# Six local-attention layers on eight cores: the first loads in another order, GpSimd's early work gated, the issue orders placed anew

## What was changed

ScalarE issues the load of the projection weights only once x has landed. The window mask is loaded after the rotary tables, under a semaphore of its own, which VectorE waits for in place of the four loads. GpSimd clears its last two buffers only after both first norms, and makes the low weight halves in three pairs: after both row maxima of the first attention, after the first second norm, and after the other one. On all four compute engines the order of steps inside a cycle is another one, and the lags with it. The last adds and the writing out of each tile (finish) stand one cycle after the tile's feed-forward on TensorE (six before) and in the same cycle on VectorE (nine before). The arithmetic and the counts of the steps are the same.

```diff
--- before.py
+++ after.py
@@ -200,7 +200,7 @@
             one.b_x, one.b_qk, one.b_sc, one.b_pt = ps[4 * r:4 * r + 4]
             sets.append(one)
 
-        names = """x_load id_load cload causal_load mload wload wo_load ffn_load qks_load out_done
+        names = """x_load id_load cload causal_load mask_load mload wload wo_load ffn_load qks_load out_done
             stats a_mean a_squared m_step a_normed a_tr a_trc a_qk a_qkc a_sc a_masked a_max a_exp a_rec
             a_ptr a_ptc a_av a_x1 y_normed y_tr x_first consts pool_zero
             w_hi_ready w_lo_ready tab_ready xs_hi_ready xs_lo_ready
@@ -243,7 +243,6 @@
             sp.dma_start(wqk_t, a["wqk_t"]).then_inc(W.cload, 16)
             sp.dma_start(bqk, a["bqk"]).then_inc(W.cload, 16)
             sp.dma_start(cmask, a["cmask"]).then_inc(W.causal_load, 16)
-            sp.dma_start(wmask_f, a["wmask"]).then_inc(W.mload, 16)
             sp.dma_start(rot[:], a["rot"]).then_inc(W.qks_load, 16)
 
             def load_qks(layer):
@@ -259,6 +258,7 @@
                 sp.dma_start(w2[0:FCH[whole], k, whole], a["w2"][layer, 128 * whole:FF]).then_inc(W.ffn_load, 16)
 
             load_qks(0)
+            sp.dma_start(wmask_f, a["wmask"]).then_inc(W.mask_load, 16)
             sp.dma_start(vecs[:], a["vecs"]).then_inc(W.mload, 16)
             sp.dma_start(centre[:], a["centre"]).then_inc(W.mload, 16)
             sp.dma_start(mean[:], a["mean"]).then_inc(W.mload, 16)
@@ -341,7 +341,7 @@
             first_rows(0)
 
             pe.wait_ge(W.consts, 2)
-            pe.wait_ge(W.mload, 16 * 4)
+            pe.wait_ge(W.mload, 16 * 3)
 
             turns = dict.fromkeys(("q", "p", "k", "v", "o", "hidden", "hidden_1", "hidden_2", "out"), 0)
 
@@ -514,66 +514,67 @@
...
-            for i in range(UNITS + 14):
+            for i in range(UNITS + 11):
...
+                for u in last_units(i, 8):
+                    finish(u)
...
-                for u in last_units(i, 11):
-                    finish(u)
...
@@ -629,7 +630,7 @@
                 normed(r).then_inc(W.a_normed, 1)
             dve.wait_ge(W.id_load, 16)
             v.tensor_copy(ident_b[:], ident[:]).then_inc(W.consts, 1)
-            dve.wait_ge(W.mload, 16 * 4)
+            dve.wait_ge(W.mask_load, 16)
             v.tensor_copy(wmask[:], wmask_f).then_inc(W.consts, 1)
             dve.wait_ge(W.causal_load, 16)
             for r, k_ in enumerate(sets):
@@ -818,69 +819,67 @@
...
-            for i in range(UNITS + 17):
+            for i in range(UNITS + 10):
...
+                for u in last_units(i, 7):
+                    finish(u)
...
-                for u in last_units(i, 14):
-                    finish(u)
...
@@ -890,6 +889,7 @@
             def copy(dst, src):
                 return A(dst, src, ACT.Copy)
 
+            act.wait_ge(W.x_load, 16)
             act.dma_start(raw[:], a["wqkv"][0]).then_inc(W.wload, 16)
 
             def square_sums(k, r):
@@ -1033,46 +1033,48 @@
...
-            for i in range(UNITS + 10):
...
+            for i in range(UNITS + 12):
...
@@ -1083,6 +1085,7 @@
             gp.memset(Y[:, :, 0:1], 0.0).then_inc(W.pool_zero, 1)
             gp.memset(k_t[:], 0.0).then_inc(W.pool_zero, 1)
             gp.memset(vring[0:WIN, 0:CPU, 0, :], 0.0).then_inc(W.pool_zero, 1)
+            pool.wait_ge(W.a_normed, B)
             gp.memset(qbd[:], 0.0).then_inc(W.pool_zero, 1)
             gp.memset(pt[:], 0.0).then_inc(W.pool_zero, 1)
 
@@ -1106,7 +1109,14 @@
                     gp.tensor_tensor(tab[:, layer % 2, k], rot[:, k], scales, ALU.mult).then_inc(W.tab_ready, 1)
 
             tables(0)
-            for c in range(CHUNKS):
+            pool.wait_ge(W.a_max, B)
+            for c in range(2):
+                split_weights(0, c)
+            pool.wait_ge(W.y_normed, 1)
+            for c in range(2, 4):
+                split_weights(0, c)
+            pool.wait_ge(W.y_normed, 2)
+            for c in range(4, CHUNKS):
                 split_weights(0, c)
 
             def add(n, s):
@@ -1138,25 +1148,26 @@
...
```

More of the change, by code:

```diff
@@ L553, in _ @@
                     project_high(CPU * u, 2)
                     project_low(CPU * u, 2)
-                for u in at(i, 1):
+                for u in at(i, 4):
                     project_high(CPU * u, 0)
[L557 to L562, removed]
+                for u in at(i, 7):
+                    variance(u)
@@ L563, in _ @@
+                for u in at(i, 5):
+                    transposes(CPU * u, 0)
+                for u in last_units(i, 8):
+                    finish(u)
+                for u in at(i, 5):
                     project_high(CPU * u + 1, 2)
                     project_low(CPU * u + 1, 2)
-                    scores(CPU * u)
-                for u in at(i, 1):
+                for u in at(i, 4):
+                    project_low(CPU * u, 0)
+                    project_high(CPU * u, 1)
+                for u in at(i, 6):
+                    probs_transposed(CPU * u + 1)
@@ L567, in _ @@
+                for u in at(i, 5):
+                    scores(CPU * u)
+                for u in at(i, 4):
+                    project_low(CPU * u, 1)
+                for u in at(i, 7):
+                    root_rows(u)
+                for u in at(i, 6):
+                    attend(CPU * u + 1)
+                for u in at(i, 5):
+                    transposes(CPU * u + 1, 0)
+                    transposes(CPU * u + 1, 1)
+                for u in at(i, 4):
                     if u == 0:
@@ L568, in _ @@
                         first_rows(1)
-                for u in at(i, 4):
[L570 to L574, removed]
-                for u in last_units(i, 11):
-                    finish(u)
+                for u in at(i, 7):
+                    hidden(u, 0)
+                for u in at(i, 6):
+                    out_projection(u, 0)
+                for u in at(i, 5):
+                    scores(CPU * u + 1)
@@ new lines, in _ @@
+                for u in at(i, 7):
+                    hidden(u, 1)
+                for u in at(i, 4):
+                    project_high(CPU * u + 1, 0)
+                    project_high(CPU * u + 1, 1)
+                    project_low(CPU * u + 1, 0)
+                    project_low(CPU * u + 1, 1)
+                for u in at(i, 7):
+                    hidden(u, 2)
+                for u in at(i, 5):
+                    probs_transposed(CPU * u)
+                for u in at(i, 6):
+                    out_projection(u, 1)
@@ L579, in _ @@
+                for u in at(i, 7):
+                    ffn_out(u)
+                for u in at(i, 4):
+                    transposes(CPU * u, 1)
+                for u in at(i, 5):
+                    attend(CPU * u)
+                for u in at(i, 6):
+                    centred_rows(u)
         @block.vector
@@ L819, in finish @@
                                 ).then_inc(W.fin_add, 1)
-            for i in range(UNITS + 17):
+            for i in range(UNITS + 10):
+                for u in at(i, 7):
+                    gate(u, 0)
+                    gate(u, 1)
+                for u in at(i, 4):
+                    root(CPU * u, 2, 5)
+                    root(CPU * u, 5, 6)
+                    root(CPU * u, 6, 7)
+                    root(CPU * u, 7, ROOT)
+                    rotate_sin(CPU * u + 1, 0)
+                for u in at(i, 7):
+                    gate(u, 2)
+                for u in at(i, 5):
+                    softmax_centre(CPU * u + 1)
+                for u in at(i, 4):
+                    rotate_cos(CPU * u + 1, 0)
+                for u in at(i, 6):
+                    add_attention(u)
+                for u in at(i, 7):
+                    add_ffn(u)
+                for u in at(i, 5):
+                    softmax_total(CPU * u + 1)
+                for u in at(i, 4):
+                    rotate_cos(CPU * u + 1, 1)
+                    rotate_sin(CPU * u + 1, 1)
@@ L822, in _ @@
                 for u in at(i, 3):
+                    split_later_rows(u)
+                for u in at(i, 4):
+                    norms(CPU * u + 1, 1)
                     norms(CPU * u + 1, 0)
-                for u in at(i, 5):
+                for u in at(i, 6):
                     variance(u)
-                for u in at(i, 3, 2):
+                for u in at(i, 4, 2):
                     root(CPU * u + 1, 0, 5)
                     root(CPU * u + 1, 5, ROOT)
-                for u in at(i, 2):
+                for u in at(i, 3):
+                    norms(CPU * u, 0)
@@ L830, in _ @@
+                for u in at(i, 4):
+                    softmax_top(CPU * u)
+                for u in at(i, 6):
+                    normalise(u)
+                for u in at(i, 4):
+                    softmax_centre(CPU * u)
+                for u in at(i, 6):
+                    add_bias(u)
+                for u in at(i, 3):
                     norms(CPU * u, 1)
+                for u in last_units(i, 7):
+                    finish(u)
```

(84 more changed lines are left out.)

## What the kernel has to compute

```python
def reference(x, w_q, b_q, w_k, b_k, Wqkv, q_scale, k_scale, Wo, ln_g, ln_b, W1, b1, W2, b2):
    # x is (16, 256, 128)
    x = x + first_attention(layernorm(x))       # 16-wide queries and keys, causal, values are the rows
    x = x + six_layers(layernorm(x))
    return x

def six_layers(x):
    for i in range(6):
        x = attn_layer(shift_tokens(x), Wqkv[i], q_scale[i], k_scale[i], Wo[i]) + x
        x = ffn_layer(shift_tokens(x), ln_g[i], ln_b[i], W1[i], b1[i], W2[i], b2[i]) + x
    return x

def attn_layer(x, Wqkv, qs, ksc, Wo):           # 16 heads of 64, windows of 32
    q, k, v = split(x @ Wqkv)
    q = rotary(l2norm(q) * qs); k = rotary(l2norm(k) * ksc)
    return local_attention(q, k, v) @ Wo        # each window sees itself and the one before

def ffn_layer(x, g, bln, W1, b1, W2, b2):
    a, gate = split(layernorm(x) * g + bln @ W1 + b1)
    return a * gelu(gate) @ W2 + b2
```

## Where the time went without the edit

| | before |
|---|---|
| runs | 518.5 us median of 3 (517.05 to 550.99) |
| profiled execution | 516.13 us; span of its slowest core 514.2 us (cores 510.5 to 514.2) |
| mean granted TensorE clock of the cores | 0.951 to 0.963 |
| busy, slowest core | PE 453.5 us (88%), VectorE 447.5 (87%), ScalarE 398.0 (77%), GpSimd 329.6 (64%) |
| DMA | 30.47 MB, mean 59 GB/s |

### One profiled run, no edit

The page is one execution under the profiler, slowest core; times in us unless marked ns, Lnnn a source line. Parts: engine busy times, 40 slices in busy tenths (PEclk is TensorE's granted clock), DMA queues, the critical chain, the costliest instruction groups (busy, mean ns, idle before and its releaser), DMA issues. The chain is left out here.

```text
span 514.2 us, 14578 instructions; the slowest of 8 cores (510.5 to 514.2 us)
## 1 busy us (share of the span) xinstructions
PE 453.5 (88%) x5144; PEld 372.0 (72%) x5144; DVE 447.5 (87%) x1264; ACT 398.0 (77%) x766; POOL 329.6 (64%) x298
## 2 busy tenths in 40 slices
PE   0544778999999999999999999999999999999965
PEld 0232557878888887888878888788888878887754
DVE  0578897999999999999999999999999999999652
ACT  1443655988989988998979899889989888889740
POOL 5143776867768677786858778677786766566200
PEclk9965769999999999999999999999999999999995
DMA  7303101107100126110053011071101120110100
GB/s 242 108 1 122 43 0 44 33 22 225 45 26 19 32 60 197 35 45 17 17 151 138 2 44 32 22 220 50 42 1 34 55 86 19 42 32 2 43 2 20
DMA packets 19891, 30.47 MB, mean 59 GB/s; under 512 B 2286, under 2 KB 12524, under 8 KB 19052
## 3 DMA queue, kind: packets, MB, share of 16 engines
q1 hardware_dynamic: 19676, 27.97, 17.6%
q10 hardware_dynamic: 144, 1.57, 0.9%
HBM read 18.26 MB, written 0.26 MB: 36 GB/s over the span
## 5 line engine op out<-in xcount | busy, mean ns | idle before, releaser
L1127 POOL TENSOR_TENSOR rotated<-rotated,root_y 128x512 f32<-128x512 f32 x96 | 99.2, 1044 | 95.1 <-DVE root_y L604 91.6
L1115 POOL TENSOR_TENSOR rotated<-rotated,turned 128x512 f32<-128x512 f32 x96 | 122.7, 1279 | 24.0 <-DVE rotated L690 19.4
L959 ACT ACTIVATE squares<-bank 128x512 f32<-128x512 f32 x96 | 54.6, 595 | 43.5 <-PE bank L372 43.5
L365 PE MATMUL bank<-w_lo,xs_hi 128*128 128x512 f32 x144 | 70.1, 487 | 13.3 <-DVE turned L702 9.5
L702 DVE TENSOR_TENSOR turned<-bank,tab 128x512 f32<-128x512 f32 x96 | 65.9, 686 | 1.8 <-ACT squares L959 1.1
L707 DVE TENSOR_REDUCE ssq<-squares 128x8 f32<-128x512 f32 x96 | 63.0, 679 | 2.5 <-ACT squares L959 2.5
L690 DVE TENSOR_TENSOR rotated<-bank,tab 128x512 f32<-128x512 f32 x96 | 63.5, 682 | 1.1 <-ACT squares L959 0.4
L387 PE MATMUL bank<-ident,rotated 128*128 128x128 f32 x384 | 61.9, 286 | 1.4 <-POOL rotated L1127 1.3
L436 PE MATMUL bank<-pt,vring 128*64 128x64 f32 x1536 | 58.3, 228 | 4.9 <-ACT X L891 1.5
L436 PEld LDWEIGHTS bank<-pt,vring 128*64 128x64 f32 x1536 | 51.7, 139 | 12.4 <-ACT pt L891 7.8
L366 PE MATMUL bank<-w_hi,xs_hi 128*128 128x512 f32 x144 | 59.3, 412 | 0.0
(11 more groups left out here) (115 smaller groups left out, 910.9 us busy)
## 6 DMA issues: line engine op xcount, KB each, us to landing
vring<-vring SPq DMA_DIRECT2D x48, 192.0 KB, 2.5
raw<-in_wqkv SPq DMA_DIRECT2D x5, 1536.0 KB, 9.7
wo<-in_wo SPq DMA_DIRECT2D x6, 512.0 KB, 5.5
w<-in_w SPq DMA_DIRECT2D x6, 341.0 KB
raw<-in_wqkv ACTq DMA_DIRECT2D x1, 1536.0 KB, 9.5
vring<-vring SPq DMA_DIRECT2D x24, 64.0 KB, 2.2
qks<-in_qks SPq DMA_DIRECT2D x6, 128.0 KB, 2.5
w<-in_w SPq DMA_DIRECT2D x6, 128.0 KB
```

The lines of the kernel that those rows point to most:

```text
L365: mm(dst[:], xh, w_lo[:, buf, cols], start=True, stop=False)
L1115: gp.tensor_tensor(x, x, turned[:, n % 2, s, :], ALU.add).then_inc((W.add_q, W.add_k)[s], 1)
L1127: gp.tensor_tensor(x, x, root_y[:, n % 2, HPC * s:HPC * s + HPC].unsqueeze(2).to_broadcast([128, HPC, DH]), ALU.mult).then_inc((W.norm_q, ...
```

## Expected

The prediction took the serial start and the loop of 24 units, with VectorE busy 76.66 of 80 us, as what counts: 518.5 - 7.5 - 1.4 - 1 = 508.6, with a small share of loop slack 508 us, range 499 to 516.

## Timing with the edit

The kernel now needs 4.0% less time.

The kernel takes 496.94 us (median of 4 runs, 496.44 to 497.33) where it took 518.02 us: the ratio is 0.9599, with a 95% interval of 0.9577 to 0.962. The profiled execution took 496.62 us, its slowest core 494.8 us (516.13 and 514.2 us before). A few single executions (one of the four before, 550.99 us) fell in a slower state of the chip; the medians hold them, the ratios leave them out.

The account below looks back on a forecast made before the run.

Parts of the forecast that it names:

- x sooner: In the serial start, x loaded alone should land near 4.5 us instead of 12.16, taking about 7.5 us off the chain.
- the later weights would not bind: In the start, projection weights issued later are needed only where ScalarE splits them, after the first scores; no cost expected.
- GpSimd off the masking, 1.4 us: In the start, two VectorE masking adds no longer beside GpSimd's low weight halves should cost some 1.4 us less.
- The loop at zero: In the loop of 24 units, nearly the same cyclic order was to gain zero, give or take 6 us.
- The way to slower: In the loop, gates ahead of the rest of the root add 0.4 us a unit, 9.6 us in all: 518 us.
- The end, 1 us: At the end, writing out three of the four last tiles moves into the drain, worth perhaps 1 us.

## Afterwards

### Why the prediction was wrong

The main cause of the measured 21 us is two separate gains of like size. The start alone (the loads and GpSimd's gates, with the old orders) takes the kernel to 508.1 us, ratio 0.9792; the new orders alone take it to 508.3 us, ratio 0.9799; their product, 0.9595, is the whole change's 0.9599 within the noise. The stretches below show less of each: they are medians of the cores in one execution, and that of the kernel before (516.13 us) was faster than the median of the runs beside these two kernels (519.45 us). The prediction of 508 us had the first (8.9 us in its sum) and put the second, the loop of the 24 units (each one tile of 128 rows through one layer), at zero, give or take 6 us.

**x sooner: right.** The forecast had x landing near 4.5 us instead of 12.16; it was in use at 4.20, and the first projection came 7.6 us earlier on the slowest core, 7.9 on the median core. The reason given, that the big weight load was in flight beside x, is borne out: with the loads changed alone x was in use at 3.7 us. The Trainium skill's page "DMA: Bandwidth & Descriptors" (Queues, rings and completion order) says that a DMA engine takes turns between the queues, packet by packet; x taking 11.4 us beside the weights and 3.4 us ahead of them agrees. That the later weights would not bind was right with no room: they landed at 16.5 us and were first read at 16.55. Another load that the change moved back does bind: VectorE copies the window mask ahead of the first attention's masking, and on three of the eight cores (copy at 16.14 to 16.73 us, once its load had landed) this held the masking back by an estimated 0.6 to 1.1 us, counted from the start of the score products as on the cores before.

**GpSimd off the masking, 1.4 us: half of it counted, and other things outweighed it.** The forecast was that the two masking adds would no longer be slowed by GpSimd's weight halves. They fell from 1.38 and 1.55 us to 0.69 each, but only the first is in the chain: from the first set's row maximum to the first projection it takes 12.6 to 12.7 us on every core, before and after, although the second set's maximum comes 0.85 us sooner. The gates won more elsewhere. With the loads changed alone, the first projection came at 33.3 us; with the gates at 31.5. What they free above all is a 128x2 scaling that sat for 3.27 us behind two clearings of buffers, because x now lands while GpSimd clears: on the slowest cores the score products begin 13.5 us after x with the loads alone, 11.5 us after it in the changed kernel. Against the kernel before, x came 8.0 us sooner on the slowest cores and the first projection 7.6 us, so what the gates and the free adds gave was lost again. The rows show two places: ScalarE's first table load (1.28 us) now stands behind its wait for x, and its squares begin 1.71 us after x is in use instead of 0.66; and the first set's score products took 2.07 us instead of 1.12 (last section). Against the first stands that two steps of the second set's first norm, 0.65 us each beside GpSimd's table products, now take 0.16. No run took the table load's new place away.

**The loop at zero: the step that failed.** The prediction said that the same steps in nearly the same cyclic order give no reason for a shorter loop, and that time could be won only where VectorE is not busy. The loop went from 18.11 to 17.80 us a unit, 6.3 us in 20 units, and all of it came out of VectorE's busy time; its idle time stayed at 0.8 us a unit. With the new orders alone and the old start the unit is 17.80 us too. Busy time is not work: an operation that is held counts as busy. One 128x16 scaling, run twice a unit, had a mean of 304 ns where its free length is 0.17 us, since in 17 of the 20 units one of the two began while GpSimd was inside a weight half or a table and ended with it, after 0.43 to 0.59 us. A list of the loop's operations by form shows it in the kernel before already.

The runs point to VectorE's order as a whole: the unit is short when none of its small operations between buffers of SBUF is held by a GpSimd instruction. In the kernel before, moving the scaling alone behind three rotations gained nothing (ratio 1.0001): the hold went on to the start of the inverse root, which follows it in small steps. Moving the next rotation too gained nothing (1.0019): it went on to the root's first square. With two gates (the feed-forward's products with the gelu) ahead of the root as well the unit fell to 18.00 us and the time by 0.4%: a third of the unit's gain, with the split of the rows held 0.12 us in its turn. These three kernels also took longer to fill (70.1, 69.3 and 68.7 us where the kernel before took 67.4), so their times show less than their units. Taking single pieces out of the changed kernel points the same way: the scaling put back, 18.20 us a unit and 506.6 us; the gates put back, 18.00 us and 501.2 us. The last 0.2 us between 18.00 and 17.80 were not tried by a run of their own, so it is not shown that VectorE's order alone, with the other engines' old orders, reaches 17.80. Rows offer enough for it: the 0.12 us, and 0.13 us between the two steps of the normalisation, where the softmax's subtraction now stands between a result and its reader (start to start 0.39 us before; after, another 0.68 us operation fills that wait).

The Trainium skill's page "SBUF — State Buffer" (Who interferes with whom) has the rule: VectorE and GpSimd share one pair of SBUF ports, whoever comes second is blocked until the first instruction ends; on VectorE this concerns operations in a two-port mode and, against a GpSimd instruction that reads SBUF, those with two SBUF inputs, not reductions or operations with at most one SBUF input outside those modes. The trace agrees: scalings (0.44 us for 0.17), squares (0.56) and the row split (0.40 for 0.28) are held; the 0.68 us reductions, the gates, which read PSUM, and the 0.20 us reciprocal of the softmax's sums (begun after at 240.67, inside GpSimd's 240.10 to 241.15) are not. In one place the measurement differs, and it decides: a hold lasted over two GpSimd instructions, not one (last section).

**The way to slower: the wrong sign.** The gates ahead of the rest of the root were named as the danger, at 0.4 us more a unit. They are part of the gain: put back, they cost 0.20 us a unit.

**The end, 1 us: about right.** The rest behind the 20 units fell from 42.8 to 41.9 us, and to 42.0 with the orders alone. That the moved writing out of the last tiles is the reason was not tried alone.

**The filling: a term that was missing.** From the first projection to the first tile's last add it fell from 67.4 to 64.4 us (median of the cores). It was 66.5 with the orders alone and 67.3 with the start alone, and cores of one kernel differ: before, one took 69.8 us with a granted clock of 0.74 and 0.62 in the stretches from 64 to 72 and to 80 us (a mix of the 1.2 and 2.4 GHz levels, TensorE busy 4.7 us of the first 8), another 67.4 us with 0.92 and 0.87 (busy 4.1 us of the first 8). With the orders alone two cores took 64.8 us, with a granted clock of 1.00 from 24 to 40 us behind the first projection; the other six took 66.3 to 67.1 us, with 0.77 to 0.85 from 32 to 40 us (TensorE busy 4.6 us of the 8 us before that on the two, 4.6 to 5.0 on the six). So where the clock falls may have a share in the filling, which no run tried alone. It is not all: over the whole filling a core before took 67.4 us at a mean granted clock of 0.87, and one after 64.2 us at 0.88. How much each gives, and why the median gains more from both parts together than from either, is open.

### What to carry to other kernels

Read the mean of each small operation against its shortest one: an engine that is 95% busy can still be held inside its own busy time, and where it sets the pace a hold can lengthen the loop (the gates put back: 0.38 us a unit held, 0.20 us a unit lost). Where VectorE and GpSimd run side by side, give GpSimd's instructions the company of reductions and PSUM reads, and place the small SBUF operations where GpSimd waits for VectorE anyway; check the whole order, since here a hold that was moved away landed on the next small operation three times. Load first what the first chain hangs on, ahead of the big loads, and look for what the loads that were put off now hold up.

### What the runs showed that was not expected

With the loads changed alone, a VectorE operation of two numbers per partition, begun 0.30 us into one GpSimd clearing, was held not to the end of that one (5.66 us) but of the next as well (7.40): 3.27 us for 0.17. With two weight halves in a row, in the loop of the kernel before, the scaling was released between them (246.12, the second going on to 247.32).

The four 16x256 products of the first set's scores took 2.07 us on the slowest core of the changed kernel and 1.12 us on that of the kernel before, behind a TensorE that was busy throughout (3.60 of 3.60 us and 3.50 of 3.50). It is not the change that makes them long: in the changed kernel four cores took 2.07 us and the other four 1.13 to 1.49, and with the orders alone, where the start is the old one, two cores took 2.07. The granted clock reads 1.00 (the 2.4 GHz level) in both stretches, but that early the row does not settle it: in the first 8 us of the filling it reads 1.00 on the four cores with 2.07 us and 0.50 to 0.71 on the others, and the 128x512 projection products take 0.65 to 0.66 us on all eight, where their mean over the whole run is 0.41 to 0.45 us. So the long products may have run at the lower level; no run shows why some cores do and others not.
